# Probabilities and values wholly in half-precision parts, with GpSimd casting the last 768 columns

**Profiler page.** One profiled execution on the slowest core, in us unless ns is written; L12 is line 12 of the kernel. 1 busy time (PEld: TensorE's weight loads), 2 busy tenths in 40 slices (PEclk: granted clock), 3 DMA queues, 4 the chain that ended last, 5 costly groups with the idle time before them and its releaser, 6 DMA issues.

```text
span 671.2 us, 15822 instructions
## 1 busy us (share of the span) xinstructions
PE 622.4 (93%) x6616; PEld 446.9 (67%) x6616; DVE 524.6 (78%) x945; ACT 522.8 (78%) x636; POOL 319.8 (48%) x419
## 2 busy tenths in 40 slices
PE   8879987999999999999999999999999998999985
PEld 6455555668665776667666676758766676768684
DVE  5966796686988778879788869797788788683886
ACT  4958883887888978887898878888888877787741
POOL 1541152246555646375463655556462455342643
PEclk9979996999999999999999999999999999999997
DMA  4000010000000100010000100001000100010001
GB/s 145 1 17 1 1 32 1 1 1 18 1 2 1 32 18 1 3 32 17 2 1 2 33 1 2 1 1 34 2 1 1 33 1 2 1 34 1 2 2 47
DMA packets 14736, 8.94 MB, mean 13 GB/s; under 512 B 705, under 2 KB 14282, under 8 KB 14666
## 3 DMA queue, kind: packets, MB, share of 16 engines
q1 hardware_dynamic: 14666, 7.94, 4.1%
HBM read 5.84 MB, written 2.10 MB: 12 GB/s over the span
## 4 chain that ended last, share of the span: by engine, by line
PE 55%; ACT 30%; DVE 9%; issue 4%; POOL 1%; POOLq 0%; ACTq 0%; DVEq 0%
PE bank L317 15%; PE score L370 13%; ACT prob L728 11%; ACT prob L720 9%; PE acc L402 7%; PE bank L352 5%; PE acc L395 4%; ACT sq L704 4%; PE acc L397 4%; PE bank L422 4%; DVE p_lo L1112 2%; ACT kT L673 2%; ACT late L682 1%; DVE p_hi L1110 1%; POOL prob L914 1%
## 5 line engine op out<-in xcount | busy, mean ns | idle before, releaser
L914 POOL TENSOR_SCALAR_AFFINE_SELECT prob<-prob 128x256 f32<-128x256 f32 x128 | 61.6, 505 | 297.8 <-ACT prob L728 297.8
L720 ACT ACTIVATE prob<-score 128x768 f32<-128x768 f32 (+1 forms) x192 | 160.8, 884 | 33.1 <-PE score L370 31.1
L370 PE MATMUL score<-qT,kT 64*128 64x512 f32 (+3 forms) x1024 | 165.9, 451 | 3.0 <-issue 2.0
L728 ACT ACTIVATE prob<-prob,exp_bias 128x1792 f32<-128x1792 f32 (+1 forms) x128 | 167.3, 1361 | 0.0
L395 PE MATMUL acc<-vs,p_hi 128*128 128x65 f16 x896 | 129.0, 193 | 8.3 <-issue 4.4
L402 PE MATMUL acc<-vs,prob 128*128 128x65 f32 x768 | 134.9, 285 | 0.0
L1112 DVE TENSOR_TENSOR p_lo<-prob,p_hi 128x1792 f16<-128x1792 f32 x64 | 132.4, 2069 | 2.2
L397 PE MATMUL acc<-vs,p_hi 128*128 128x64 f16 x896 | 128.8, 194 | 0.0
L397 PE MATMUL acc<-vs,p_lo 128*128 128x64 f16 x896 | 128.4, 194 | 0.0
L395 PE MATMUL acc<-vs,p_lo 128*128 128x65 f16 x896 | 128.2, 193 | 0.0
L370 PEld LDWEIGHTS score<-qT,kT 64*128 64x128 f32 x1024 | 85.4, 186 | 63.0 <-issue 36.2
(11 more groups left out here) (145 smaller groups left out, 878.7 us busy)
## 6 DMA issues: line engine op xcount, KB each, us to landing
xin<-in_L_attn_tokens_dram SPq DMA_DIRECT2D x8, 256.0 KB, 2.8
xres<-in_L_attn_tokens_dram SPq DMA_DIRECT2D x8, 256.0 KB, 3.2
out_dram<-res SPq DMA_DIRECT2D x7, 256.0 KB, 2.4
prob<-in_L_attn_Wkv_dram SPq DMA_DIRECT2D x2, 256.0 KB, 4.3
prob<-in_L_attn_Wq_dram SPq DMA_DIRECT2D x1, 384.0 KB, 4.4
w_out<-in_L_attn_Wout_dram SPq DMA_DIRECT2D x1, 256.0 KB
out_dram<-res SPq DMA_DIRECT2D x2, 128.0 KB, 1.8
late<-dft_dram SPq DMA_DIRECT2D x1, 192.0 KB
```

Source lines behind the costliest of these rows:

```text
L370: mm = pe.matmul(s[:, h, at:at + N - j * P], kT[i % 2][rows, j * P:(j + 1) * P], qT[i % 2][rows, g, j * P:N], start=True, stop=True)
L720: act.activation(prob[q % 3][:, at:at + 2 * w].rearrange("p (g n) -> p g n", g=2), score[(UNITS * k + u) % 2][:, :, 0:w], ACT.Tanh).then_i ...
L728: act.activation(prob[q % 3][:, part], prob[q % 3][:, part], ACT.Exp, bias=exp_bias[:, 0:1], scale=SOFTCLAMP * DH ** -0.5).then_inc(exp_do ...
L914: gp.affine_select(out=blk, in_=blk, compare_op=ALU.is_ge, fill=0.0, base=0, pattern=[[0, 2], [1, P]], channel_multiplier=-1).then_inc(mas ...
```

**Old kernel.**

- median of 3 runs: 671.37 us (671.35 to 672.66)
- the profiled execution: 672.9 us, span 671.2 us
- mean granted clock of TensorE: 0.981
- busy: matrix products / weight loads: 622.4 us (93%) / 446.9 us (67%)
- busy: VectorE: 524.6 us (78%)
- busy: ScalarE: 522.8 us (78%)
- busy: GpSimd: 319.8 us (48%)
- chain that ended last: PE 55%, ACT 30%, DVE 9%, issue 4%

**Computes.**

```
x = rmsnorm(layernorm(tokens)) * norm_w
q = l2norm(x @ Wq) * (q_gamma + 1) * 8        # 16 heads of 64
k = l2norm(x @ Wk) * (k_gamma + 1) * 8        # 8 heads of 64, each for two query heads
v = x @ Wv
sim  = tanh(q k^T / 50) * 50 / 8 ; causal mask
attn = softmax(sim)                            # f32
o    = (sum over the two query heads of attn @ v) @ Wout
x1   = tokens + layernorm(o)
out  = x1 + layernorm(ifft(fft(layernorm(x1)) @ w) + bias)
```

**Patch.** The half-precision parts now span all 2560 columns. VectorE casts and subtracts the first 1792 as before; GpSimd casts the last 768 after its fourth mask, and VectorE subtracts them in a second instruction, after waiting for that cast. All products with the values are half precision, tile by tile with the two heads inside, and the output tiles t = 2, 3 wait for the second subtraction. All four value tiles are split by GpSimd, one per quarter of a batch for the last two. ScalarE's reuse of a probability buffer waits for the subtractions of three units ago, no longer for its products. From the third batch on, the inverse norms of a batch's four tiles are formed in one chain of 13 steps rather than two, and the normalizations follow it.

```diff
-        vf = [sb(f"vf{i}", [P, KH, DH]) for i in range(HALF_J)]
-        vs16 = [sb(f"vs16_{i}", [P, HALF_J, KH, 2 * DH + 2], FP16) for i in range(2)]
-        vs32 = {t: [sb(f"vs32_{t}_{i}", [P, KH, DH + 1]) for i in range(3 if t == HALF_J else 2)]
-                for t in range(HALF_J, T)}
+        vf = [sb(f"vf{i}", [P, KH, DH]) for i in range(T)]
+        vs = [sb(f"vs{i}", [P, T, KH, 2 * DH + 2], FP16) for i in range(2)]
-        p_hi = [sb(f"p_hi{i}", [P, P_HALF], FP16) for i in range(2)]
-        p_lo = [sb(f"p_lo{i}", [P, P_HALF], FP16) for i in range(2)]
+        p_hi = [sb(f"p_hi{i}", [P, P_LEN], FP16) for i in range(2)]
+        p_lo = [sb(f"p_lo{i}", [P, P_LEN], FP16) for i in range(2)]
...
-                wait(pe, lo_done, q + 1)
-                wait(pe, mask_done, 4 * (q + 1))
+                wait(pe, lo_done, 2 * q + 1)
...
-                for h in range(2):
-                    head = 2 * (k // G) + h
-                    for t in range(T):
+                for t in range(T):
+                    if t == 2:
+                        wait(pe, lo_done, 2 * q + 2)
+                    for h in range(2):
+                        head = 2 * (k // G) + h
                         o = acc[:, h, t * (DH + 1):(t + 1) * (DH + 1)]
                         for j in range(t + 1):
                             at = P_AT[j][h] + (t - j) * P
-                            if j < HALF_J:
-                                for part, pr in enumerate((p_hi, p_lo)):
...
-                            else:
-                                vs = vs32[j][b % len(vs32[j])]
-                                mm = pe.matmul(o, prob[q % 3][:, at:at + P], vs[:, head, :],
-                                               start=False, stop=(j == t))
+                            for part, pr in enumerate((p_hi, p_lo)):
+                                pe.matmul(o, pr[k % 2][:, at:at + P], vs[par][:, j, head, 0:DH + 1],
+                                          start=(j == 0 and part == 0), stop=False)
+                                mm = pe.matmul(o[:, 0:DH], pr[k % 2][:, at:at + P], vs[par][:, j, head, DH + 2:],
+                                               start=False, stop=(j == t and part == 1))
...
-                    wait(act, av_done, q - 2)
+                    wait(act, lo_done, 2 * (q - 2))
...
+                wait(gp, mask_done, 4 * (q + 1))
+                wait(gp, av_done, q - 1)
+                gp.tensor_copy(p_hi[k % 2][:, P_HALF:], pr[:, P_HALF:]).then_inc(hi_rest_done, 1)
...
-                    if prep and i == (1 if post else 2):
-                        v_halves(nb, 1 - par)
+                    if post and prep and i >= 1:
+                        for t in ((0, 1), (2,), (3,))[i - 1]:
+                            v_halves(nb, t, 1 - par)
...
-                tiles = slice(0, T) if m == 0 else slice(2 * part, 2 * part + 2)
+                tiles = slice(2 * part, 2 * part + 2) if m == 1 else slice(0, T)
...
-                ve.tensor_copy(p_hi[k % 2][:], prob[q % 3][:, 0:P_HALF]).then_inc(hi_done, 1)
+                ve.tensor_copy(p_hi[k % 2][:, 0:P_HALF], prob[q % 3][:, 0:P_HALF]).then_inc(hi_done, 1)
                 wait(ve, hi_done, q + 1)
-                ve.tensor_tensor(p_lo[k % 2][:], prob[q % 3][:, 0:P_HALF], p_hi[k % 2][:], ALU.subtract)\
-                  .then_inc(lo_done, 1)
+                ve.tensor_tensor(p_lo[k % 2][:, 0:P_HALF], prob[q % 3][:, 0:P_HALF], p_hi[k % 2][:, 0:P_HALF],
+                                 ALU.subtract).then_inc(lo_done, 1)
+                wait(ve, hi_rest_done, q + 1)
+                ve.tensor_tensor(p_lo[k % 2][:, P_HALF:], prob[q % 3][:, P_HALF:], p_hi[k % 2][:, P_HALF:],
+                                 ALU.subtract).then_inc(lo_done, 1)
...
                     if post and prep and i == 1:
                         sum_squares(nb, 3)
-                        normalize(nb, 1, 1 - par)
...
-                    if post and prep and i >= 2:
-                        normalize(nb, i, 1 - par)
+                    if post and prep and i == 2:
+                        normalize(nb, 1, 1 - par)
+                    if post and prep and i == 3:
+                        normalize(nb, 2, 1 - par)
+                        normalize(nb, 3, 1 - par)
...
                     if post and prep and i == 1:
-                        inverse_norms(nb, 1, 1 - par)
+                        inverse_norms(nb, 0, 1 - par)
+                        normalize(nb, 0, 1 - par)
```

More of the change, by code:

```diff
@@ L40 @@
 P_HALF = 1792
-HALF_J = 2
 LAST_WARM = 12
@@ L188, in build @@
         token_done = sem("token_done")
-        v16_done = sem("v16_done")
+        v_done = sem("v_done")
         sq_done = sem("sq_done"); ssq_done = sem("ssq_done"); rn_chain = sem("rn_chain"); norm_done = sem("norm_done")
         s_done = sem("s_done"); tanh_done = sem("tanh_done"); exp_done = sem("exp_done")
-        mask_done = sem("mask_done"); hi_done = sem("hi_done"); lo_done = sem("lo_done"); av_done = sem("av_done")
+        mask_done = sem("mask_done"); hi_done = sem("hi_done"); hi_rest_done = sem("hi_rest_done"); lo_done = sem("lo_done"); av_done = sem("av_done")
         rden_done = sem("rden_done"); og_done = sem("og_done"); o_done = sem("o_done")
@@ L383, in values @@
                 if k == 0:
-                    wait(pe, v16_done, 2 * HALF_J * (b + 1))
-                    for t in range(HALF_J, T):
-                        wait(pe, *copied(*tile_use(b, t, 3)))
-                for h in range(2):
-                    head = 2 * (k // G) + h
-                    for t in range(T):
+                    wait(pe, v_done, 2 * T * (b + 1))
+                for t in range(T):
[3 more added lines that the diff above has]
+                        head = 2 * (k // G) + h
                         o = acc[:, h, t * (DH + 1):(t + 1) * (DH + 1)]
@@ L654, in v_copy @@
                     wait(act, token_done, 2 * (m + 1))
[L655 to L661, removed]
+                wait(act, v_done, 2 * T * (m - 1) + 2 * (t + 1))
                 wait(act, *written(*use))
-                act.activation(dst, bank_of(*use)[:].rearrange("p (h d) -> p h d", d=DH), ACT.Copy,
+                act.activation(vf[t][:], bank_of(*use)[:].rearrange("p (h d) -> p h d", d=DH), ACT.Copy,
                                scale=v_scale[par][:, t:t + 1]).then_inc(copied(*use)[0], 1)
@@ L851, in _ @@
             for i in range(2):
[L852 to L856, removed]
+                gp.memset(vs[i][:, :, :, DH:DH + 1], 1.0).then_inc(s_gp, 1)
+            gp.wait_ge(s_gp, 3)
             gp.sem_inc(s_const, 1)
@@ L894, in center_tokens, with v_halves @@
                       .then_inc(x_centered, 1)
-            def v_halves(m, par):
+            def v_halves(m, t, par):
                 wait(gp, av_done, UN * (m - 1))
[L899 to L904, removed]
+                wait(gp, *copied(*tile_use(m, t, 3)))
+                gp.tensor_copy(vs[par][:, t, :, 0:DH], vf[t][:]).then_inc(v_done, 1)
+                wait(gp, v_done, 2 * T * m + 2 * t + 1)
+                gp.tensor_tensor(vs[par][:, t, :, DH + 2:], vf[t][:], vs[par][:, t, :, 0:DH], ALU.subtract)\
+                  .then_inc(v_done, 1)
             def mask(b, k):
@@ L936, in iteration @@
                         center_tokens(b + 2, par)
-                    if prep and i == (1 if post else 2):
-                        v_halves(nb, 1 - par)
+                    if post and prep and i >= 1:
+                        for t in ((0, 1), (2,), (3,))[i - 1]:
+                            v_halves(nb, t, 1 - par)
+                    if b == 0 and i >= 2:
+                        for t in (2 * i - 4, 2 * i - 3):
+                            v_halves(1, t, 1)
                     if post and i == 2:
@@ L944, in _ @@
             center_tokens(1, 1)
-            v_halves(0, 0)
+            for t in range(T):
+                v_halves(0, t, 0)
             batches(iteration)
@@ L1064, in inverse_norms @@
                 r = rn[:, tiles, heads]
-                chain, step = 2 * m + part, 0
+                chain, step = (2 * m + part if m < 2 else m + 2), 0
                 def then(ins):
@@ L1071, in then @@
                     wait(ve, rn_chain, RN_STEPS * chain + step)
-                wait(ve, ssq_done, (1, T)[part] if m == 0 else T * m + 2 * part + 2)
+                wait(ve, ssq_done, (1, T)[part] if m == 0 else T * m + tiles.stop)
                 wait(ve, token_done, 2 * m + 1)
@@ L1215, in iteration @@
                         sum_squares(2, 1)
-                        inverse_norms(2, 0, 0)
                     if post and prep and i == 1:
                         sum_squares(nb, 3)
-                        normalize(nb, 1, 1 - par)
                     if post and i == 2:
                         out_stats(b, p)
-                    if post and prep and i >= 2:
-                        normalize(nb, i, 1 - par)
+                    if post and prep and i == 2:
```

(4 more changed lines are left out.)

**After the run.** The kernel now needs 6.2% more time.

The changed kernel takes 714.5 us (median of 4 runs, 712.8 to 715.59) against 671.96 us for the kernel before: a ratio of 1.0619 with a 95% interval of 1.0591 to 1.0647. It is slower by 6%, where 646 us was forecast.

The account below looks back on a forecast made before the run. TensorE, busy 93% of the span, was taken to bound the kernel: about 46 us off it gave a floor near 626 us; about 20 of those lost to VectorE's wait made 646 us, range 628 to 665 us.

Parts of the forecast that it names:

- 20 lost: Of TensorE's 46 us saving, about 20 us expected lost to VectorE standing for GpSimd's cast, with almost no slack against TensorE.
- VectorE's load: Second subtraction on VectorE, 768 more columns: 0.89 us per unit, 57 us in all; with waits, VectorE near 605 us.
- TensorE's saving: Four half-precision products replace each f32 product, saving about 0.12 us, 384 times: about 46 us, floor near 626 us.
- The new wait: VectorE stands for GpSimd's cast before its second subtraction, up to about 1 us, at half the units some 30 us.
- still fits: GpSimd's new cast, about 2.4 us per unit, 150 us, plus 40 us of splitting: GpSimd reaches some 510 us, and fits.
- The strongest way to a slower kernel: VectorE stands for GpSimd's cast every unit, its products with memory slow GpSimd: near 680 us; slower by over 0.2%: chance 0.09.
- The regrouped inverse norms: The single chain of inverse norms gives some microseconds back on VectorE.

**Why the prediction was wrong.**

The main cause: the second subtraction, which VectorE does on the last 768 columns of each unit after waiting for GpSimd's cast, costs 42.2 us together with that wait. With it left out, and all other work as in the changed kernel, the time was 672.25 us instead of 714.5, the time of the kernel before. The cheaper products, which were to pay for it, give only 14 us: put alone into the kernel before, on halves of zeros, they made it 659.29 us from 673.27. GpSimd's cast takes 10.9 us of those away (661.35 us with neither the cast nor the second subtraction, 672.25 with the cast). The prediction had 46 us gained and 20 lost; the runs have 14 gained, and 42, 11 and 2 lost.

- **VectorE's load was priced a little low, and then used in the wrong way.** This is the step that failed. The prediction gave 0.89 us for the subtraction and about 30 us for the waits; measured were 1.15 us and 29.6 us. It then said that this "puts VectorE near 605 us and leaves it almost no slack against TensorE" (it came to 591.9 us of work and 29.6 of waits), and took the loss as 20 us, where 42.2 us were measured. It compared sums of busy time, as if an engine with some share free could take on work with little delay to the others. But VectorE's work on a unit is a link between exp and the products, and between the products and the next scores. TensorE keeps a fixed order, has one accumulator, and may not go on to the next scores before it has done the products that stand before them. So a delay on VectorE in this link can pass to TensorE, then to ScalarE. That it did is shown by the run without the second subtraction: TensorE's idle time before the products was 29.3 us there and 50.1 us with it, ScalarE's for want of scores 18.7 and 70.9 us, though VectorE was idle for 122 of 714 us. Not all of it passes on: 73.6 us of new work and 29.6 us of waits cost 42.2 us.
- **TensorE's saving was right as work and wrong as time.** The prediction priced the exchange of one f32 product for four half-precision ones at 0.12 us, 384 times, 46 us, and put the floor at 626 us "if nothing else binds". TensorE's busy time did fall by 41.9 us with the cheap products alone. But the kernel fell by 14 us. A busy share of 93% was read as a bound, while the chain that ended last had TensorE on it for only 55%, with ScalarE at 30% in turn with it. With less to do, TensorE reached its waits sooner and stood there: its idle time rose by 29 us.
- **One stage shows the mechanism.** In a middle batch, VectorE weighs the third and then the fourth unit's sums: it takes them out of TensorE's accumulator, divided by their denominators, and so frees it for the next products. The time between the two grew from 10.1 us (323.33 to 333.46 us in the kernel before) to 14.7 us (336.56 to 351.25 us), and of these 1.13 and 1.87 us are the two new subtractions and 0.72 us a wait for the cast; VectorE's older casts and subtractions there grew by 1 us in sum. TensorE, which stood nowhere in this stretch before, waited 4.07 us for the weighing, then worked at a granted clock of 0.50 (1.2 GHz) and took 4.5 us for products that take 2.5 us at full clock. ScalarE stood 5.46 us for the scores behind them. Other stages gave part of that back: the batch grew by 4.2 us.
- **The new wait was foreseen at the right size, and taking it away didn't help.** The prediction worried about VectorE standing for GpSimd's cast, about 1 us in half the units; it did so in 32 of 64, for 29.6 us. With that cast done by VectorE itself, so that its last cast waited only 3 us for GpSimd's masks, the kernel took 719.8 us. Nor did it help to put the weighing ahead of the second subtraction in half the units: that took 710.57 us, and the products waited as long as before (51.2 us for 50.1), in part for the subtraction instead of for the weighing. The reading that fits these runs is that the time counts which must pass on VectorE and GpSimd between a unit's exp and its products, whether as work or as wait. How the 42.2 us divide between the two wasn't measured.
- **GpSimd "still fits" was true of its load and not of its time.** Its cast cost 1.54 us in the mean where 2.4 us was forecast, and it reached 447.6 us, 63%, where some 510 us was forecast. The prediction put its cost to the kernel at nothing beyond VectorE's wait; with the second subtraction left out, the cast alone cost 10.9 us.
- **The strongest way to a slower kernel** named the right engines (VectorE standing for GpSimd, each slowing the other) and put the end near 680 us; it too added up one engine's time, and all slower outcomes together had a chance of 0.09.
- **The regrouped inverse norms** were forecast to give "some microseconds back" to VectorE. VectorE's busy time is lower with them by 19 us (591.9 against 610.8 when they were undone), but the kernel is some 4 us slower with them than without (714.5 against 710.69).

The prediction had no term for TensorE's clock. With the second subtraction TensorE's same 7384 products kept it busy for 599.1 us at a mean granted clock of 0.947; without it, for 581.9 us at 0.980. Of the 45.5 us between the two profiled executions TensorE thus spent 17.2 us in the same work done more slowly and 28.3 us in standing longer. How much of the standing follows in turn from the slower work stays open: no run kept TensorE busy through its waits. It also wasn't tried whether a longer lag between exp and the products, with a fourth probability buffer, would take the subtraction off the loop.

**What to carry to other kernels.**

Before work is moved from the busiest engine to one with time to spare, follow one unit through all engines: work that lands between a producer and the next consumer in a fixed order can lengthen the kernel, whatever the busy shares say. Here 74 us of such work and 30 us of waits cost 42 us, on an engine that was idle for 122 us. A busy share of 93% doesn't mean that each microsecond saved there is gained. The engine's share of the chain that ended last was the nearer guide here (55% of 41.9 us would be 23, and 14 was gained), and one run with the saving alone and dummy data tells it before the prices are paid. An engine whose load is right can still be in the wrong place.

**What was not expected of the hardware.**

GpSimd's and VectorE's instructions can hold each other up for almost a whole instruction. The timeline of the changed kernel, both engines:

```profile
338.54 2.11 DVE L1099 TENSOR_TENSOR p_lo<-prob,p_hi 128x1792 f16<-128x1792 f32 x1
...
338.83 2.50 POOL L902 CAST p_hi<-prob 128x768 f16<-128x768 f32 x1
...
347.52 2.77 POOL L882 TENSOR_TENSOR vs<-vf,vs 128x512 f16<-128x512 f32 x1
...
349.23 1.87 DVE L1102 TENSOR_TENSOR p_lo<-prob,p_hi 128x768 f16<-128x768 f32 x1
...
354.24 0.82 POOL L902 CAST p_hi<-prob 128x768 f16<-128x768 f32 x1
...
361.09 0.95 DVE L1102 TENSOR_TENSOR p_lo<-prob,p_hi 128x768 f16<-128x768 f32 x1
```

The same cast takes GpSimd 0.82 us at 354.24 us, where VectorE is mostly in batch-norm statistics, and 2.50 us when it starts during VectorE's subtraction: it ended at 341.33 us, 0.68 us after the subtraction's end at 340.65 us. The same subtraction takes VectorE 0.95 us at 361.09 us, where GpSimd stands idle, and 1.87 us when it starts during GpSimd's subtraction: it ended 0.81 us after that one's end at 350.29 us. In the Trainium skill, the page "SBUF — State Buffer", section "SBUF: two separate sides", says that the two engines share one pair of ports as "an exclusive lock, not a bandwidth split", and that a VectorE instruction with two SBUF inputs and a GpSimd instruction that reads SBUF are such a case. These durations agree with that to within 0.15 us: the second to start needed little less than its undisturbed time after the first had ended.

So the mean of such an instruction is a poor price for another place: the prediction scaled GpSimd's cast of 512 columns, 1592 ns in the mean, to 2.4 us for 768 columns; the mean was 1.54 us, and the single ones go from 0.82 to 2.50 us.
